# The order of stores and stacks on the DMA queue at the opening of cross attention

**Trace summary.** One profiled execution on the slowest core, in us unless ns is written; L12 is line 12 of the kernel. 1 busy time (PEld: TensorE's weight loads), 2 busy tenths in 40 slices (PEclk: granted clock), 3 DMA queues, 4 the chain that ended last, 5 costly groups with the idle time before them and its releaser, 6 DMA issues.

```text
span 974.6 us, 26169 instructions
## 1 busy us (share of the span) xinstructions
PE 818.4 (84%) x10336; PEld 640.2 (66%) x10336; DVE 568.3 (58%) x1218; ACT 484.5 (50%) x732; POOL 271.2 (28%) x232
## 2 busy tenths in 40 slices
PE   6979864799999999999999898887865678866998
PEld 4777653276666676666777677775644567754687
DVE  4456263756566666666666525665777875534545
ACT  3575562376666667666677575443421232320332
POOL 3032224333333333333333100111322554530000
PEclk9999987599999999999999899998997699975999
DMA  6000007867788888888887707000001212200000
GB/s 236 2 0 0 1 27 135 180 158 158 167 174 167 170 170 172 173 170 162 167 173 163 166 2 237 0 1 22 1 2 44 87 45 88 88 5 18 1 1 19
DMA packets 74012, 91.49 MB, mean 94 GB/s; under 512 B 5212, under 2 KB 65636, under 8 KB 73956
## 3 DMA queue, kind: packets, MB, share of 16 engines
q1 hardware_dynamic: 73958, 90.73, 39.9%
HBM read 63.41 MB, written 18.91 MB: 84 GB/s over the span
## 4 chain that ended last, share of the span: by engine, by line
PE 43%; DMA 21%; issue 12%; DVE 9%; POOL 7%; ACT 5%; SPq 3%; POOLq 0%; ACTq 0%; DVEq 0%
PE ps L243 40%; DMA k_parts<-FW 10%; DMA arena<-k_parts 8%; PE ps L466 3%; SPq L391 3%; ACT arena L996 2%; DVE arena L1723 2%; POOL FW L312 2%; POOL FW L317 2%; ACT FW L1044 1%; POOL FW L315 1%; ACT QS L1014 1%; DVE XN L1613 1%; DMA arena<-in_ctx_t 1%; DMA X<-in_x 1%
## 5 line engine op out<-in xcount | busy, mean ns | idle before, releaser
L243 PE MATMUL ps<-arena 125*32 125x112 f32 (+8 forms) x5744 | 305.6, 268 | 37.6 <-POOL arena L1355 13.7
L1404 DVE TENSOR_REDUCE arena<-ps 112x1 f32<-112x500 f32 x384 | 243.1, 674 | 160.8 <-PE ps L243 159.5
L243 PEld LDWEIGHTS ps<-arena 125*32 125x32 f32 (+5 forms) x5744 | 237.1, 133 | 97.3 <-issue 80.8
L1121 ACT ACTIVATE arena<-ps 125x896 f32<-125x896 f32 x192 | 174.3, 917 | 79.9 <-PE ps L243 79.0
L243 PE MATMUL ps<-arena,QS 56*64 56x65 f32 (+2 forms) x1344 | 181.2, 293 | 32.4 <-DMA arena<-k_parts 12.2
L996 ACT ACTIVATE arena<-ps 125x512 f32<-125x512 f32 (+8 forms) x149 | 103.2, 703 | 167.6 <-PE ps L243 109.5
L243 PEld LDWEIGHTS ps<-QS,arena 97*125 97x125 bf16 x1536 | 110.2, 139 | 41.7 <-issue 39.7
L243 PEld LDWEIGHTS ps<-arena,QS 56*64 56x64 f32 (+3 forms) x1344 | 93.8, 156 | 60.2 <-issue 36.7
L243 PE MATMUL ps<-QS,arena 97*125 (+1 forms) x1536 | 125.5, 226 | 0.7 <-ACT QS L996 0.7
L312 POOL TENSOR_TENSOR FW<-FW 128x500 f32<-128x500 f32 x45 | 51.2, 1137 | 235.2 <-ACT FW L1044 235.2
L297 POOL TENSOR_TENSOR rstd<-vr,CT 128x2 f32<-128x2 f32 x24 | 16.7, 698 | 206.9 <-DVE vr L288 206.9
(11 more groups left out here) (156 smaller groups left out, 831.7 us busy)
## 6 DMA issues: line engine op xcount, KB each, us to landing
k_parts<-FW SPq DMA_DIRECT2D x48, 375.0 KB, 4.9
arena<-k_parts SPq DMA_DIRECT2D x48, 375.0 KB, 5.1
arena<-in_ctx_t SPq DMA_DIRECT2D x16, 750.0 KB, 5.4
arena<-k_parts SPq DMA_DIRECT2D x48, 250.0 KB, 5.6
QS<-arena SPq DMA_DIRECT2D x32, 256.0 KB, 2.6
arena<-k_parts SPq DMA_DIRECT2D x48, 125.0 KB, 5.8
arena<-in_l_w SPq DMA_DIRECT2D x1, 2048.0 KB, 12.0
FW<-in_f_w SPq DMA_DIRECT2D x1, 1024.0 KB
```

Source lines behind the costliest of these rows:

```text
L243: return nc.tensor.matmul(o, lhsT, rhs, start=start, stop=stop, **kw)
L1121: nc.scalar.activation(PX[kt % 3][0:KN].rearrange("p (a h) q -> p a (h q)", a=2), ps[0:KN, 2 * (kt % 2):2 * (kt % 2) + 2, 0:4 * XQ], ACT.E ...
L1404: nc.vector.tensor_reduce(MX[0:XQ, q % XG, q // XG:q // XG + 1], ps[0:XQ, 5 - q % 2 if opening else 5 + q % 2, 0:KC], AX.X, ALU.max)\
```

**Starting point.**

- time, median of 3 runs: 974.48 us (974.0 to 974.96)
- the profiled execution's own time: 976.38 us
- its span: 974.6 us
- busy PE (TensorE matmul) / DVE (VectorE) / ACT (ScalarE) / POOL (GpSimd): 84% / 58% / 50% / 28%
- mean granted TensorE clock: 0.933 of full speed
- the chain that ended last: PE / DMA / issue / DVE / POOL / SPq (sync queue): 43% / 21% / 12% / 9% / 7% / 3%
- of it, stores to the scratch (k_parts<-FW) / stacks (arena<-k_parts): 10% / 8%

**Task.**

```python
def _L0_xattn_ref(Q, K, V, ...):            # 16 heads of width 8
    q = _split_heads(Q @ W_q.T + b_q)
    k = _split_heads(K @ W_k.T + b_k)       # K, V: the context, 1500 rows per batch
    v = _split_heads(V @ W_v.T + b_v)
    scores = jnp.einsum('bhqd,bhkd->bhqk', q, k) / jnp.sqrt(jnp.float32(D_K))
    probs = jax.nn.softmax(scores, axis=-1)
    ctx = jnp.einsum('bhqk,bhkd->bhqd', probs, v)
    return ctx @ W_o.T + b_o
```

**Change tried.** The three stores of batch 0 are issued in a row, ahead of the wait for the attention outputs and of the transfer of ones into `KS[0]`; the three stacks follow. For batch 1, the three stores are issued in a row, then the three stacks. Each stack still waits for its own store.

```diff
             for u in (0, 1):
                 sp.dma_start(CX[u], ctx_t[u, :, :]).then_inc((cross_ctx0, cross_ctx1)[u], 16)
-            sp.wait_ge(attn_pv, PAIRS)
-            sp.wait_ge(load_ones, 16)
-            sp.dma_start(KS[0][SHIFT:SHIFT + 1], ones_scratch).then_inc(load_ones, 16)
             outs, ins_ = (cross_out0, cross_out1, cross_out2), (cross_in0, cross_in1, cross_in2)
...
             for n in range(THIRDS):
                 store_third(0, 0, n)
+            sp.wait_ge(attn_pv, PAIRS)
+            sp.wait_ge(load_ones, 16)
+            sp.dma_start(KS[0][SHIFT:SHIFT + 1], ones_scratch).then_inc(load_ones, 16)
+            for n in range(THIRDS):
                 stack_third(0, 0, n, True)
             sp.wait_ge(attn_proj, PAIRS)
             sp.wait_ge(load_ones, 32)
             sp.dma_start(KS[1][SHIFT:SHIFT + 1], ones_scratch).then_inc(load_ones, 16)
             for n in range(THIRDS):
                 store_third(1, 1, n)
+            for n in range(THIRDS):
                 stack_third(1, 1, n, True)
```

**Forecast.** The prediction took a chain of transfers and queue instructions to bound 140 to 194 us; 10.2 us from the token copy and 2.34 from the context wait sum to 12.5, less about half a microsecond: 962.5 us, between 958 and 968.

**Outcome.** Faster: a run takes 1.3% less time than it did.

The kernel after takes 965.19 us in the median of 4 runs (964.56 to 966.21), against 974.72 us for the kernel before in the median of 4 (974.0 to 977.13): 9.5 us less, and a ratio of 0.9874 with a 95% interval of [0.9831, 0.9916]. The time lies inside the forecast range and 2.7 us above the forecast 962.5. The profiled execution took 964.56 us, its span is 962.8 us and its mean granted clock 0.942.

What follows compares the result with a forecast made beforehand.

Steps and rivals of the forecast that it cites:

- The token copy: ScalarE's copy of the transposed tokens, second batch: waits only for normalization and two transposes, starts near 151.5 us, 10.2 us earlier.
- TensorE mostly waits from 140 to 194 us: Opening before the loop: a chain of transfers and queue instructions binds around 140 to 194 us while TensorE mostly waits; unpriced.
- all queries, first scores and maxima follow the token copy: Opening before the loop: all queries, first scores and maxima come behind ScalarE's copy of the transposed tokens; no separate size.
- The wait for the context: TensorE's wait for the context load, which ends last before the change: 2.34 us, claimed to go as well.
- sum of 12.5 us: Whole gain claimed in the opening, before about half a microsecond is given back for overlapping transfers.
- the load leaves the queue about 20 us earlier: Sync queue: the context load leaves some 20 us earlier, so TensorE's wait for it goes.
- What is given back: About half a microsecond of the gain, lost to transfers that now overlap.
- the loop keeps its pace: The later loop starts earlier and keeps its pace; no further gain or loss claimed.
- The rival of the forecast: Opening: transfers slow each other, second batch's stacks hold up first scores by 2 to 3 us; about 977 us; slower: 0.04.

**Why the prediction was right, and where a term of it was not.**

**The main cause.** In the old order each store on the sync queue stood behind the landing of the store before it, because the stack between them waits for that landing. This one order held up two things: ScalarE, which may overwrite a key part only after its store has landed and has the copy of the transposed tokens (the token copy) behind that in its program, and the tail of the queue, which brings the stacks and the next context. In a row the stores shorten both: the third store of batch 0 left at 140.23 us instead of 153.67, and the load of the third batch's context at 166.92 instead of 187.04. Measured from the end of the attention outputs (the issue of the ones into `KS[0]`, which waits for them), the first key copy of the loop over batches came 12.66 us sooner (44.71 against 57.37 us), and the time fell by 9.5 us (974.72 to 965.19), in a second measurement of both kernels by 15.2 us (983.44 to 968.24). With only batch 0's stores in a row the ratio to the kernel before was 0.9895, with only batch 1's 0.9987 [0.9958, 1.0016]: batch 0's stores carry the effect. With batch 0's stores in a row but behind the wait for the attention outputs it was 0.9894 [0.9857, 0.993], so it is the order that pays, and not mainly the earlier start. ScalarE's idle time for stores, over the stretch of 125 to 225 us in the view of waits of the kernel before (total us, times, longest), was

```profile
ACT FW L1043 <- DMA k_parts<-FW: 14.2, 3, 6.4
```

and no such line is left after.

**The token copy: right.** The forecast was that the stores land near 145 us and the token copy then waits for the normalization and two transposes alone, 10.2 us sooner. It came 10.8 us sooner from the attention outputs (11.77 against 22.56 us). The third store left at 140.23 us and took 3.6 us, so it landed near 143.8, and the token copy at 152.64 waited 1.99 us for TensorE's transposes. Two statements of the forecast around this step were too wide, without a price in its sum. It said that TensorE mostly waits from 140 to 194 us: in the kernel before it was busy 33.67 of these 54 us, and mostly stood only until the token copy (4.54 us busy of the 17 from 145 to 162); behind that its first scores alternate with VectorE's maxima. And it said that all queries, first scores and maxima follow the token copy: two score matmuls started at 153.52 and two maxima at 154.19, ahead of the copy at 161.75, and only the others stood behind it.

**The wait for the context: a term that was wrong.** The forecast added 2.34 us, TensorE's wait for the third batch's context, to the sum. That wait cost nothing where it stood: in the kernel before, ScalarE would not have taken the projected keys any sooner, as its timeline shows, and the kernel after has the same order behind it:

```profile
191.69 4.57 ACT L1014 ACTIVATE QS<-arena,CT 96x448 bf16<-96x448 f32 x8
...
196.56 0.68 ACT L1043 ACTIVATE FW<-ps,PC 128x500 bf16<-128x500 f32 x1 [0.30 <-ACT QS L1014]
```

```profile
180.70 4.57 ACT L1016 ACTIVATE QS<-arena,CT 96x448 bf16<-96x448 f32 x8
...
185.58 0.68 ACT L1045 ACTIVATE FW<-ps,PC 128x500 bf16<-128x500 f32 x1 [0.30 <-ACT QS L1016]
```

In the kernel before eight query copies end at 196.26 us and the key copy follows 0.30 us behind them, while TensorE's projection had started at 194.01. With only batch 1's stores in a row the wait was gone, and the key copy came no sooner (57.78 us from the attention outputs against 57.37). The step that failed is the reading of a wait on TensorE as time on the path, without a look at what its consumer was doing.

**What came in its place.** From the token copy to the loop's first key copy the kernel took 34.81 us before and 32.94 after: 1.87 us less. Of that 1.74 us is in the first group of query projections right behind the token copy, the same 16 matmuls in both kernels. The timeline, before and then after:

```profile
162.09 3.73 PE L243 MATMUL ps<-XNT,arena 128*96 128x128 f32 x16 [7.09 <-ACT XNT L996]
```

```profile
152.97 1.99 PE L243 MATMUL ps<-XNT,arena 128*96 128x128 f32 x16 [0.26 <-ACT XNT L998]
```

Before, TensorE had stood idle for 7.09 us, and the granted clock in 162 to 166 us was 0.50 in the mean, the lower of its two levels (1.2 GHz); after, it had stood for 0.26 us, and the clock in 152 to 155 us was 1.00 (2.4 GHz). With batch 0's stores in a row but behind the attention wait, TensorE had stood 2.94 us for a stack shortly before, the clock in 157 to 160 us was 0.50, the matmuls of these projections were again slow (348 ns in the median, as before; 272 after), and the stretch took 34.80 us again. So the clock accounts for nearly all of it. The forecast had no such term. That its sum of 12.5 us comes so near to the 12.66 of the trace is in part luck: 10.8 and 1.87 us stand where it had 10.2 and 2.34.

**The context's place does matter, once ScalarE is free.** The forecast said only that the load leaves the queue about 20 us earlier; it left at 166.92 instead of 187.04. With batch 1's key parts in a second buffer, so that none of ScalarE's copies waits for a store, and the old queue order, TensorE stood 9.66 us for the context and the ratio was 0.9967 [0.9936, 0.9998]; with the context load also moved ahead of batch 1's stores it was 0.9928 [0.9904, 0.9952], and TensorE still stood 13.6 us for stacks in five waits. With batch 0's stores in a row and batch 1 store by store TensorE stood 4.68 us for the context and ScalarE 2.26 us behind it. A forecast that looked at ScalarE's wait alone would have held for the change and failed for the second buffer.

**What is given back: half a microsecond was forecast.** Counted from the attention outputs, the stores on the chain came 13.8, 10.4, 12.0 and 11.9 us sooner in the first four batches of the loop, and 11.8 at the last, against 12.66 us at the loop's entry. So about 0.8 us is lost, near the forecast, but not in one place and not in the opening, where the forecast put it: the store of the first batch took 6.44 us (5.09 before), that of the second 4.77 (6.23 before), and the stretch of TensorE between them 9.62 us (8.04 before). What makes these differ was not tested. From the third batch on the loop keeps its pace, as forecast. The measured 9.5 us is less than the trace's 11.9 and the second measurement's 15.2 more; both 95% intervals of the ratio ([0.9831, 0.9916] and [0.9797, 0.9895]) hold 11.9 us, and what of the difference is chance was not resolved.

**The rival of the forecast** was that transfers in flight together slow each other until the stacks are late and the time rises to about 977 us. The stacks took longer, but not to that point. DMA view of 134 to 162 us, KB each and median us from issue to landing, before:

```profile
k_parts<-FW SPq DMA_DIRECT2D x3, 375.0 KB, 5.9
arena<-k_parts SPq DMA_DIRECT2D x3, 375.0 KB, 5.1
...
arena<-k_parts SPq DMA_DIRECT2D x3, 125.0 KB, 5.8
```

and after:

```profile
k_parts<-FW SPq DMA_DIRECT2D x6, 375.0 KB, 3.6
arena<-k_parts SPq DMA_DIRECT2D x4, 375.0 KB, 7.0
...
arena<-k_parts SPq DMA_DIRECT2D x3, 125.0 KB, 9.0
```

The counts of 6 and 4 hold the first transfers of batch 1 as well; batch 0's alone (view of 134 to 147 us) took 3.6 us for a store and 8.1 to 9.0 us for a stack's transfers in the median. So a stack takes about 3 us longer than before, but batch 0's third is issued at 145.35 instead of 160.13 us. The Trainium skill ("DMA: Bandwidth & Descriptors", section "Rules for kernel authors") has as its way to overlap transfers with compute to issue early and wait late. The trace agrees for the stores: issued from 136.10 us on, the copy of ScalarE that overwrites the third part, at 148.91, waited for TensorE and not for them. The Trainium skill ("DMA: Bandwidth & Descriptors", section "Two DMAs through the same engine are not ordered") asks for a wait on the first transfer's semaphore where a second one reads what it wrote. Each stack keeps that wait here, and no run here left it out.

**What to carry to other kernels.**

On one queue, a transfer that waits for the landing of another holds up every independent transfer behind it (here the third store, until 153.67 us instead of 140.23): issue all that is ready first, and the dependent ones behind. Before counting a wait of the profile as time to be won, look whether the consumer of its result was free: here 2.34 us of TensorE's waiting lay under ScalarE's copies, and removing it alone, with only batch 1's stores in a row, won nothing that shows (ratio 0.9987 [0.9958, 1.0016], and the next copy of ScalarE no sooner). And where one order feeds two waits, freeing one of them can show little until the other goes as well: a second buffer that freed ScalarE alone gave a ratio of 0.9967, and 0.9928 once the context load was moved, too.

**What the hardware showed that was not expected.**

The granted clock of TensorE added to the gain. The same 16 projections behind the token copy took 3.73 us in the kernel before, where the engine had stood for 7.09 us and the clock was 0.50, and 1.99 us in the kernel after, where it had stood for 0.26 us and the clock was 1.00. They took 3.73 us again with only batch 1's stores in a row (7.57 us of standing), and 1.99 us with only batch 0's in a row and with the second buffer. In 140 to 160 us as a whole the clock was 0.82 in the mean before and 1.00 after. View of windows (stretch, length, busy us and count of PE, PEld, DVE, ACT, POOL; clock, DMA share, GB/s), before and then after:

```profile
140.00:160.00 20.00, 9.54 (x65) 7.64 (x63) 4.56 (x13) 5.90 (x11) 6.43 (x7) 0.82 0.66 136
```

```profile
140.00:160.00 20.00, 16.39 (x134) 12.79 (x129) 9.22 (x21) 10.31 (x18) 8.90 (x10) 1.00 0.96 180
```

These windows hold different work, as the kernel after is ahead. In the 20 us behind them, where scores and maxima alternate, it is the other way round: 0.67 before and 0.54 after.

The stores also landed faster in a row than between stacks (3.6 against 5.9 us in the median of the DMA view). Single stores point to what stood beside them: the first store of the kernel before, with no stack in flight yet, took 3.93 us, the next two, issued behind a stack, 5.89 and 6.38. No run here varied this alone.
